# Token-contiguous storage of turned queries, keys and values in a two-stage macaron block

### What is the reference?

```python
h = _rmsnorm(x, gamma1)
q = (h @ Wq + bq).reshape(b, t, H, HD)                       # H = HD = 16
kv = ((h @ Wdown + bdown) @ Wup + bup).reshape(b, t, H, 2 * HD)
k, v = jnp.split(kv, 2, axis=-1)
att = jnp.einsum('bthd,btgd->bthg', q, k) / np.sqrt(HD).astype(np.float32)
att = jax.nn.softmax(att, axis=-1)
out = jnp.einsum('bthg,btgd->bthd', att, v).reshape(b, t, D)
x = x + (out @ Wo + bo)
...
x = x + 0.5 * ffn(layernorm(x)); x = x + attention(layernorm(x)); x = x + 0.5 * ffn(layernorm(x))
```

### Which lines change?

The free axes of the three buffers are put in another order: the token (block) index `r` of 32 is now the innermost one. What writes and reads them is adapted; sizes, types, engines, waits and the order of the work are the same.

```diff
-        qc = [sb(f"qc{n}", [P, NR, 2, H]) for n in range(2)]
+        qc = [sb(f"qc{n}", [P, 2, H, NR]) for n in range(2)]
...
-        kvcs = kvcs_more[:, NR * 2 * HD:].rearrange("p (a r w d) -> p a r w d", a=3, w=2, d=HD)
+        kvcs = kvcs_more[:, NR * 2 * HD:].rearrange("p (a w d r) -> p a w d r", a=3, w=2, d=HD)
...
-                                       queries_[:, r, :, :], keys[1][:, r, 0, :, 0:HD], start=True, stop=True, skip_group_check=True)
+                                       queries_[:, :, :, r].rearrange("p u h -> p (u h)"), keys[1][:, r, 0, :, 0:HD], start=True, stop=True, skip_group_check=True)
...
-                    ins = emit(kvx[c % 2][:, rows, :, t4, 0:HD].rearrange("p r w d -> p (r w) d"),
-                               kvc[c % 3][:, rows, :, :].rearrange("p r w d -> p (r w) d"), mask4[:, t4:t4 + 1])
+                    ins = emit(kvx[c % 2][:, rows, :, t4, 0:HD],
+                               kvc[c % 3][:, :, :, rows].rearrange("p w d r -> p r w d"), mask4[:, t4:t4 + 1])
...
-                    e.transpose(qc[p][:, :, 1, :].rearrange("p r h -> p h r"), src).then_inc(s_q_turned, 1)
+                    e.transpose(qc[p][:, 1, :, :], src).then_inc(s_q_turned, 1)
...
-                    e.transpose(kvc[n][:, :, 0, :].rearrange("p r h -> p h r"),
+                    e.transpose(kvc[n][:, 0],
                                 kv[:, 0].rearrange("p b g d -> p g b d"))
-                    e.transpose(kvc[n][:, :, 1, :].rearrange("p r h -> p h r"),
+                    e.transpose(kvc[n][:, 1],
                                 kv[:, 1].rearrange("p b g d -> p d b g")).then_inc(s_kv_turned, 1)
...
-                    e.activation(qc[p][0:HALF, :, 0, :], qc[p][0:HALF, :, 1, :], ACT.Copy).then_inc(s_q_up, 1)
+                    e.activation(qc[p][0:HALF, 0, :, :], qc[p][0:HALF, 1, :, :], ACT.Copy).then_inc(s_q_up, 1)
...
-                    e.memset(qc[p][0:HALF, :, 1, :], 0.0).then_inc(s_q_zero, 1)
+                    e.memset(qc[p][0:HALF, 1, :, :], 0.0).then_inc(s_q_zero, 1)
```

More of the change, by code:

```diff
@@ L584, in macaron @@
         qk = [x.rearrange("p (w g n) -> p w g n", w=2, g=NHG) for x in (
-            kvcs[:, 0:2].rearrange("p a r w d -> p (a r w d)"), late[:, 0:4 * BANK])]
+            kvcs[:, 0:2].rearrange("p a w d r -> p (a w d r)"), late[:, 0:4 * BANK])]
         v = [x.rearrange("p (i d) -> p i d", i=NT) for x in (
-            kvcs[:, 2].rearrange("p r w d -> p (r w d)"), late[:, 4 * BANK:6 * BANK])]
+            kvcs[:, 2].rearrange("p w d r -> p (w d r)"), late[:, 4 * BANK:6 * BANK])]
         mr = [oT[:, 0, 0, n * NQ:(n + 1) * NQ] for n in range(2)]
@@ L1452, in pool_program @@
             for q in qc:
-                e.memset(q[:, :, 0, :], 0.0).then_inc(s_pad, 1)
+                e.memset(q[:, 0, :, :], 0.0).then_inc(s_pad, 1)
             e.memset(at[:, :, :, :], 0.0).then_inc(s_pad, 1)
```

### What did one profiled run look like?

One profiled execution on the slowest core, in us unless ns is written; L12 is line 12 of the kernel. 1 busy time (PEld: TensorE's weight loads), 2 busy tenths in 40 slices (PEclk: granted clock), 3 DMA queues, 4 the chain that ended last, 5 costly groups with the idle time before them and its releaser, 6 DMA issues.

```text
span 1033.7 us, 28419 instructions
## 1 busy us (share of the span) xinstructions
PE 990.4 (96%) x11328; PEld 778.7 (75%) x11328; DVE 815.1 (79%) x1236; ACT 675.6 (65%) x1411; POOL 768.1 (74%) x789
## 2 busy tenths in 40 slices
PE   7899999999999989999999999878999999999998
PEld 6688888888888866666666666557888888788886
DVE  7787777787785479999999999997777777776754
ACT  5777467475674458777778777676774675655742
POOL 7968778596674459889899899996686685865734
PEclk8999999999999999999999999999999999999999
DMA  6210000000000000000000000000000000000001
GB/s 207 74 42 3 2 2 1 2 3 1 3 2 1 2 1 2 2 2 1 2 1 3 2 2 2 2 1 2 3 22 2 23 2 22 22 2 22 22 2 41
DMA packets 7855, 14.22 MB, mean 14 GB/s; under 512 B 1833, under 2 KB 5548, under 8 KB 7726
## 3 DMA queue, kind: packets, MB, share of 16 engines
q1 hardware_dynamic: 7726, 12.41, 3.5%
HBM read 8.21 MB, written 4.19 MB: 12 GB/s over the span
## 4 chain that ended last, share of the span: by engine, by line
PE 81%; DVE 9%; POOL 4%; issue 4%; ACT 1%; DVEq 0%; POOLq 0%; ACTq 0%
PE psum L492 54%; PE psum L900 5%; PE psum L910 4%; PE psum L926 4%; PE psum L665 3%; PE psum L676 3%; DVE oT L1197 3%; DVE late L1203 3%; PE psum L811 2%; POOL kvx L1591 1%; PE psum L802 1%; PE psum L826 1%; PE psum L792 1%; PE psum L752 1%; POOL late L1591 1%
## 5 line engine op out<-in xcount | busy, mean ns | idle before, releaser
L492 PE MATMUL psum<-we,h 128*128 128x512 f32 x1536 | 393.5, 401 | 0.0
L492 PEld LDWEIGHTS psum<-we,h 128*128 128x128 f32 x1536 | 277.4, 188 | 59.2 <-issue 0.2
L1171 DVE SCALAR_TENSOR_TENSOR X<-psum,gate,X 128x256 f32<-128x256 f32 x260 | 125.1, 481 | 60.0 <-PE psum L492 50.4
L1549 POOL TENSOR_TENSOR late<-late 128x512 f32<-128x512 f32 x63 | 81.3, 1290 | 121.9 <-ACT late L1345 121.9
L1407 ACT ACTIVATE kvx<-psum 128x1024 f32<-128x1024 f32 x126 | 129.1, 1025 | 62.4 <-PE psum L910 60.8
L1197 DVE TENSOR_REDUCE oT<-psum 128x128 fp32r<-128x1024 f32 x128 | 154.4, 1217 | 15.2 <-PE psum L900 14.7
L1345 ACT ACTIVATE late<-psum,gate 128x256 f32<-128x256 f32 x252 | 104.4, 465 | 89.4 <-PE psum L492 54.6
L1203 DVE TENSOR_REDUCE late<-kvx 128x256 f32<-128x2048 f32 x63 | 143.3, 2275 | 0.2 <-POOL late L1591 0.2
L1591 POOL TENSOR_TENSOR kvx<-kvx,late 128x2048 f32<-128x2048 f32 x32 | 125.3, 3915 | 16.4 <-ACT late L1414 16.4
L1591 POOL TENSOR_TENSOR late<-kvx,late 128x2048 f32<-128x2048 f32 x31 | 122.1, 3938 | 19.9 <-ACT late L1414 19.9
L1266 ACT ACTIVATE kvx<-kvcs,mask 128x512 f32<-128x512 f32 x132 | 86.3, 728 | 27.8 <-DVE kvcs L1071 25.5
(11 more groups left out here) (171 smaller groups left out, 1972.8 us busy)
## 6 DMA issues: line engine op xcount, KB each, us to landing
X<-in_L_attn_hidden_states SPq DMA_DIRECT2D x8, 512.0 KB, 4.9
out<-X SPq DMA_DIRECT2D x7, 512.0 KB, 2.6
X<-in_L_ffn_We SPq DMA_DIRECT2D x2, 1024.0 KB, 10.0
out<-X SPq DMA_DIRECT2D x1, 384.0 KB, 2.3
kvx<-in_L_ffn_Wq SPq DMA_DIRECT2D x1, 256.0 KB, 3.0
kvx<-in_L_ffn_Wup SPq DMA_DIRECT2D x2, 128.0 KB, 2.7
kvx<-in_L_ffn_Wo SPq DMA_DIRECT2D x1, 256.0 KB, 4.1
X<-in_L_attn_Wk SPq DMA_DIRECT2D x1, 256.0 KB, 3.0
```

The source lines that it names most:

```text
L492: ins = e.matmul(out_ap, l, r, start=(n == 0), stop=(n == len(terms) - 1))
L1171: e.scalar_tensor_tensor(out=xi, in0=psum[:, u % 3, w * D:(w + 1) * D], scalar=gate[k % 2][:, i, 2 * n + w:2 * n + w + 1], in1=xi, op0=ALU ...
L1549: own.step(e.tensor_tensor(y[:, 0:2, :], y[:, 0:2, :], y[:, 2:4, :], ALU.add))
```

### What were the times without the change?

| | |
|---|---|
| median of 3 runs | 1035.9 us (1035.76 to 1036.86) |
| span of the profiled execution | 1033.7 us |
| TensorE busy, matmul | 990.4 us, 96% of the span |
| TensorE busy, weight loads | 778.7 us, 75% |
| VectorE busy | 815.1 us, 79% |
| GpSimd busy | 768.1 us, 74% |
| ScalarE busy | 675.6 us, 65% |
| chain that ended last | TensorE 81%, VectorE 9%, GpSimd 4% |

### Did it help?

The edit cost 6.1% of the run time.

The changed kernel took 1099.97 us (median of 4 runs, 1096.19 to 1102.07), beside 1036.38 us for the kernel before. That is the median of four runs, one of which took 4388.43 us; the other three are those of the page before, with a median of 1035.9 us, and the ratio is of them alone. It is 1.0611 with a 95% interval of 1.0590 to 1.0632: 63 us slower.

A forecast was written before the change was run, and what follows sets the result against it. TensorE was taken to bound the feed-forward stages. Strided loads, 18 to 30 us, plus 5 for the copies' delay, less 5 for shorter turns, gave about 20 us more: 1055 us, range 1031 to 1073 us.

The forecast's parts named there:

- TensorE sets the pace of the feed-forward stages: In the two feed-forward stages TensorE is busy 310.54 of 315 us, so VectorE's gain alone can hardly be seen.
- The turns lose 0.4 us each: On VectorE, each of 96 turns falls from about 1.12 us toward 0.712, some 40 us in all.
- Worth 3 to 6 us at the end: Of some 40 us saved on VectorE, TensorE was expected to see 3 to 6 us, at the start above all.
- Strided loads for the score products cost 18 to 30 us: TensorE's 64 loads a piece slow: 0.55 us a piece, 18 us for 32 pieces, or 30 us at half speed.
- The rate of VectorE's strided writes, 1.59: VectorE's strided turns cost 1.59 times gapless ones (1.13 to 0.712); used for TensorE's reads, which no row showed.
- The masked copies grow by up to 1.6 us a piece: Strided reads lengthen ScalarE's 2.61 and GpSimd's 2.76 us by up to 1.6, less 0.8 from two turns before them.
- Only some 5 us of that delay reach TensorE: Scores start 0.4 us after GpSimd's copies end, so part of the copies' delay reaches TensorE, some 5 us over all.

### Why the prediction had the direction and missed the size

The forecast was 1055 us, within 1031 to 1073 us; measured were 1099.97 us, beside 1036.38 us before. The main cause of the 63 us is the masked copies of keys and values, which now read elements 128 bytes apart: 0.73 us became 1.24 us on ScalarE and 0.71 became 1.22 us on GpSimd. With the change kept but those reads made gapless again (which mixes the elements, and so serves for the time alone), the kernel took 1037.70 us. That the direction was right is in good part luck: the forecast put the loss on TensorE's strided loads, and let what the copies add and what the shorter turns save cancel at 5 us each.

- **TensorE sets the pace of the feed-forward stages: right.** Before, it was busy for 310.54 of the 315 us from 30 to 345 us. This is also why the gain on VectorE could hardly show.
- **The turns lose 0.4 us each: right. Worth 3 to 6 us at the end: not shown.** They fell from 1.13 us to between 0.67 and 0.71 us, yet with all turns short, strided loads kept and copies back at their old time, the kernel was 1.0012 times the time before. Two kernels with strided loads and short copies, which differ in the turns of keys and values alone, took 1039.66 us with long ones and 1037.70 us with short ones: 2.0 us. What the queries' turn gave is not separated from the loads.
- **Strided loads for the score products cost 18 to 30 us: the term was too large.** The rate of VectorE's strided writes, 1.59, was carried over to TensorE, and the 1055 us took the sum near its low end. The loads of a piece (256 tokens) went from 0.94 to 1.17 us, a factor of 1.25, which is 7 us over 32 pieces if nothing hides it. The queries' new layout alone, loads and shorter turn together, took 1039.66 us, 3.5 us more than before. With all loads strided and the copies gapless, a batch (two pieces) of the steady part took 41.5 us (796.97 to 838.45 us) in place of 41.0.
- **The masked copies grow by up to 1.6 us a piece: nearly right.** They grew by 1.9 us on GpSimd (2.76 to 4.70) and 2.1 us on ScalarE (2.61 to 4.72), a factor of 1.7 to 1.8. The Trainium skill (GPSIMD Engine Reference, section "Performance pitfalls for Q7 kernels") gives half as much again, about 2.9 cycles an element in place of 1.9, for kernels on GpSimd's own cores that read SBUF with a step over 8 bytes. The trace agrees in direction and shows more for this copy, 1217 ns to 712, and the measurement decides.
- **Only some 5 us of that delay reach TensorE: this is the step that failed.** Copies longer by 1.6 us, less 0.8 us from the shorter turns, would be 26 us over 32 pieces if all of it reached TensorE; that only 5 of them do stood on no row. The runs showed some 60 us: keys and values stored the new way alone cost 59 us (1095.59 us), and making their reads gapless gave back 62. In the steady part the 0.8 us were not given back either. GpSimd's mean, 225 of 315 us busy, suggests room, but in the stretch of a batch (two pieces) that holds both pieces' copies it already worked almost without a pause (17.84 of 18.50 us). That stretch grew by 4.0 us to 22.5 us, about the 3.9 us by which its two sets of copies grew, and TensorE now waits for their end, 24.0 us in 19 waits over the whole run. A batch went from 41.0 to 44.7 us, and to the same 44.7 us when GpSimd's copies alone were long.
- **One way was not thought of.** ScalarE's order puts the copies for the next piece ahead of the exponentials of this one, so longer copies also hold up those: in one such place the exponential started 2.75 us after its input was ready. With GpSimd's copies short and ScalarE's long, TensorE waited 21.6 us for exponentials and the kernel took 1083.52 us; the reverse took 1082.01 us. Either half alone costs over 45 us and both cost 63, so the two delays mostly overlap. Up to the seventh scores of the first stage GpSimd's long copies alone cost 7 us, ScalarE's alone 11 and both 12; why ScalarE's weigh more there stays open.
- **The clock was not in the sum.** TensorE's pauses came with stretches at a granted clock of 0.66 to 0.83; up to some 12 us of the loss fit that, by the mean clocks of 0.997 and 0.986. It is not the main cause: with GpSimd's copies alone long the mean clock was 0.994 to 0.998, beside 0.994 to 0.999 for the kernel before, and 46 us were lost all the same. With gapless copies the profiled mean was 0.997 again.

An order of the work computed anew with the longer durations did not help: 1108.68 us. So nothing here shows that the order was merely fitted to short copies; whether another order could hide the longer ones stays open.

### What carries over to other kernels?

A layout that makes one write gapless makes its readers strided, and here each piece had one turn of keys, one of values and one of queries to gain 0.4 us each, while eight copies of the same data lost 0.5 us each: count the readers, and on which engines they run, before moving the stride. An engine's mean busy share does not tell of the stretch in which the change acts (GpSimd: 225 of 315 us, but 17.84 of 18.50); look at whether the engine pauses between the step's input and the step that waits for it. And where an engine works in order, a longer instruction also delays what stands behind it, even for another piece of the work.

### What did the runs show of the hardware?

The same stride of 128 bytes between fp32 elements does not have the same price on every engine. For 128x512 elements ScalarE's copy went from 728 to 1241 ns and GpSimd's from 712 to 1217 ns, about 1.0 ns an element more on both, for reads. VectorE's turn went from 706 ns without gaps to 1130 ns, 0.8 ns an element more, for writes. TensorE's loads of 32 columns went from 110 to 156 ns each, and from one per 14.7 ns to one per 18.3 ns (0.94 and 1.17 us for 64, with their matmuls beside them), a smaller factor than on the other engines. The Trainium skill (SBUF — State Buffer, section "Door 1: The DMA port swizzle") says that accesses must hit a line of 16 bytes at least twice for full bandwidth; all four engines agree with it in that strided is slower, by factors from 1.25 (by the rate of the loads) to 1.7.
